# Applying five of the layer norms on VectorE instead of ScalarE, from mean and scale

## The diff under test

The normalizations of the four mixer blocks and of the last attention block leave ScalarE's program. VectorE's program applies them at the same steps of the schedules, as (x - mean) * rstd, from `mv` and `rstd`, after the power alone. GpSimd still computes `shift`. The norms "e", "f" and the first three "a" stay on ScalarE.

```diff
@@ scalar engine @@
             mix_schedule(..., t2=lambda b: rms_hi(1, b), up=relu,
-                         norm=lambda b: ln_norm(("m", b)), tl=xt_out, route_act=routing_act)
+                         tl=xt_out, route_act=routing_act)
...
-            ln_norm(("a", LAST))
             share_schedule(...)
@@ vector engine @@
+            def ln_norm(n):
+                dve.wait_ge(ln_pw, 2 * n_rank[n] + 1)
+                for t in range(TT):
+                    x = xt[:, n[1] * TT + t, 0:D]
+                    ins = nc.vector.tensor_scalar(x, x, mv[:, t, 0:1], rstd[:, t:t + 1], ALU.subtract, ALU.mult)
+                ins.then_inc(ln_x, 1)
...
             mix_schedule(...,
-                         stats=lambda b: mix_stats(b),
+                         stats=lambda b: mix_stats(b), norm=lambda b: ln_norm(("m", b)),
                          route=route_start, route_more=route_more, rank=ranks, slot=slot_rows, msum=mask_sum)
...
             ln_stats(("a", LAST))
+            ln_norm(("a", LAST))
```

More of the change, by code:

```diff
@@ L806, in _ @@
                          proj=in_out, conv=conv_act, prod=y_high, x1=lambda b: squares(1, b),
-                         t2=lambda b: rms_hi(1, b), up=relu, norm=lambda b: ln_norm(("m", b)), tl=xt_out, route_act=routing_act)
+                         t2=lambda b: rms_hi(1, b), up=relu, tl=xt_out, route_act=routing_act)
             def tile_x(layer, j):
```

## What the kernel has to compute

```python
def _layernorm(x, axis=-1, eps=1e-05):
    m = jnp.mean(x, axis=axis, keepdims=True)
    v = jnp.var(x, axis=axis, keepdims=True)
    return (x - m) / jnp.sqrt(v + eps)

x = _layernorm(x + mixer(x))        # norm "m"
x = _layernorm(x + moe(x))          # norm "e"
x = _layernorm(x + attention(x))    # norm "a"
x = _layernorm(x + moe2(x))         # norm "f"
```

## Where the time went without the edit

| | |
|---|---|
| median of 3 runs | 1482.99 us |
| lowest, highest | 1476.64, 1487.77 us |
| the profiled execution: time, span | 1482.19 us, 1480.4 us |
| granted TensorE clock, mean of the span | 0.94 |
| busy: PE, DVE, ACT, POOL | 1291.0, 875.4, 663.6, 607.9 us |

### Profiler output for the unedited kernel

The page is one execution under the profiler, slowest core; times in us unless marked ns, Lnnn a source line. Parts: engine busy times, 40 slices in busy tenths (PEclk is TensorE's granted clock), DMA queues, the critical chain, the costliest instruction groups (busy, mean ns, idle before and its releaser), DMA issues.

```text
span 1480.4 us, 23078 instructions
## 1 busy us (share of the span) xinstructions
PE 1291.0 (87%) x7316; PEld 1035.0 (70%) x7316; DVE 875.4 (59%) x2521; ACT 663.6 (45%) x1673; POOL 607.9 (41%) x596
## 2 busy tenths in 40 slices
PE   4798867189999999599999999989996789999995
PEld 3687766146555565499989899988996666666674
DVE  4556654335544544278778888888785444444443
ACT  5535522034433343256656666655664223333332
POOL 0421634756666675300021203412314327776743
PEclk9899988589999999799999999999998899999998
DMA  4100101569999897400010100100101149999966
GB/s 126 47 1 1 50 21 61 204 239 354 357 344 359 316 351 267 149 1 1 1 29 3 39 1 29 63 9 23 38 12 48 53 143 323 327 331 323 330 224 211
DMA packets 75239, 215.10 MB, mean 145 GB/s; under 512 B 13936, under 2 KB 35056, under 8 KB 75120
## 3 DMA queue, kind: packets, MB, share of 16 engines
q1 hardware_dynamic: 50160, 147.25, 27.8%
q0 software_dynamic: 22848, 64.28, 13.0%
q10 hardware_dynamic: 2112, 2.10, 0.4%
HBM read 170.97 MB, written 42.60 MB: 144 GB/s over the span
## 4 chain that ended last, share of the span: by engine, by line
PE 50%; POOL 14%; issue 13%; DVE 11%; DMA 6%; ACT 5%; POOLq 0%; SPq 0%; ACTq 0%; DVEq 0%
PE ps L468 27%; PE ps L1560 9%; PE ps L1583 5%; DMA xg<-xs,xix 4%; POOL xs L605 4%; POOL ys L623 4%; POOL xg L617 4%; PE ps L1646 3%; PE ps L1549 2%; PE ps L1572 1%; ACT pr L875 1%; DVE cacc L1011 1%; DVE smx L1298 1%; DVE bst L1041 1%; POOL yl L594 1%
## 5 line engine op out<-in xcount | busy, mean ns | idle before, releaser
L1560 PE MATMUL ps<-wg,xts 128*128 128x448 f32 (+1 forms) x696 | 297.0, 509 | 0.3 <-issue 0.3
L617 POOL DMA_INDIRECT xg<-xs,xix x174 | 167.4, 962 | 67.4 <-issue 53.3
L1583 PE MATMUL ps<-wg,ats 112*128 112x256 f32 (+1 forms) x696 | 191.0, 397 | 2.0 <-DVE ats L1238 1.0
L1583 PEld LDWEIGHTS ps<-wg,ats 112*128 112x128 f32 (+1 forms) x696 | 118.6, 190 | 97.2 <-DVE ats L1238 87.6
L575 POOL TENSOR_TENSOR rstd<-vin,half_c 128x4 f32<-128x4 f32 x16 | 16.4, 1022 | 379.7 <-DVE neg L1053 379.7
L605 POOL DMA_INDIRECT xs<-xt,slots x128 | 130.1, 1016 | 99.7 <-DVE slots L1137 62.6
L1238 DVE COPY ats<-ps 112x256 f32<-112x256 f32 (+1 forms) x174 | 73.5, 422 | 142.9 <-PE ps L1572 142.9
L623 POOL DMA_INDIRECT ys<-pl,yix x116 | 117.7, 1015 | 78.2 <-ACT pl L836 38.1
L821 ACT ACTIVATE sg<-ps 128x224 f32<-128x224 f32 (+1 forms) x174 | 59.0, 339 | 184.4 <-PE ps L1560 184.4
L875 ACT ACTIVATE pr<-ps,smx 128x256 f32<-128x256 f32 x256 | 117.4, 477 | 3.1 <-DVE smx L1300 3.0
L1560 PEld LDWEIGHTS ps<-wg,xts 128*128 128x128 f32 x696 | 106.4, 193 | 1.6 <-issue 1.3
(11 more groups left out here) (258 smaller groups left out, 3614.4 us busy)
## 6 DMA issues: line engine op xcount, KB each, us to landing
wg<-in_moe SPq DMA_DIRECT2D x95, 704.0 KB, 6.2
wg<-in_moe SPq DMA_DIRECT2D x79, 608.0 KB, 5.6
pl<-ys SPq DMA_DIRECT2D x18, 512.0 KB, 3.8
wg<-ys SPq DMA_DIRECT2D x14, 512.0 KB, 6.3
pl<-in_w_att SPq DMA_DIRECT2D x10, 512.0 KB, 7.7
mraw<-in_w_mix SPq DMA_DIRECT2D x7, 512.0 KB, 4.4
xg<-xs,xix POOLq DMA_INDIRECT x174, 5.2
xt<-in_x SPq DMA_DIRECT2D x4, 512.0 KB, 5.9
```

The costliest lines, as they stand in the source:

```text
L617: pool.indirect_dma_start(xg[g % NX][:].bitcast(U32), None, xs, bass.IndirectOffsetOnAxis(ap=xix[:, j:j + 1], axis=0)).then_inc(xg_in[g % ...
L1560: mm = nc.tensor.matmul(ps[:, 2 + g % 2, 0:n], xts[g % 2][:, c], wg[g % NW][:, c * n:(c + 1) * n], start=c == 0, stop=c == DC - 1, skip_gr ...
L1583: mm = nc.tensor.matmul(ps[:, 6 + g % 2, 0:D], ats[g % 2][0:n, k], wg[g % NW][0:n, o + k * D:o + (k + 1) * D], start=k == 0, stop=k == 1, ...
```

## Forecast, written ahead of the run

The prediction took a relay between engines, not one engine's busy time, to bound the kernel where the change acts. Two gains of 1.3 us summed to 2.6 us, giving 1480 us, between 1474 and 1486.

## Measured

Run time stayed within half a per cent, down by 0.45%.

| | before | after |
|---|---|---|
| median of 19 runs each | 1480.91 us | 1474.82 us |
| lowest, highest | 1474.4, 1488.51 us | 1468.78, 1480.07 us |
| the profiled execution: time, span | 1482.19, 1480.4 us | 1470.92, 1469.1 us |

The ratio is 0.9955, 95% interval 0.9939 to 0.9972: 4.1 to 9.0 us less. The three runs known before the forecast, with a median of 1482.99 us, are among the 19. The two profiled executions differ by 11.3 us, more than the medians do; so the gain has to be read from single stretches.

What follows compares the result with a forecast made beforehand.

Steps and rivals of the forecast that it cites:

- The sum: Whole kernel: 2 x 1.3 = 2.6 us gained, from the second mixer block and the last attention norm, 0.2% of the span.
- The wait that bounds the second block: Second mixer block: TensorE idles 4.59 us for ScalarE's norm; VectorE ends it at 117.4 instead of 118.7, 1.3 us earlier.
- The cost: Moved norms on VectorE: four 128x256 normalizations estimated at 1.41 us, the time of the four statistics of the same shape.
- the last attention norm: Last attention norm: the subtraction behind it starts about 1.3 us earlier, and that reaches the last scatter and the gathers.
- The failed step: Third mixer block: 1.3 us should be absorbed inside TensorE's wait of up to 3.7 us for GpSimd's low halves of y.
- The fourth block: Fourth mixer block: VectorE is free for the norm later than ScalarE was, so no gain is counted.
- the norm behind it: Behind the last mixer block: GpSimd's scatters set the time, so no gain is counted.
- The way to the other side: Two blocks: VectorE's queue delays convolution taps and low halves by 1.4 us; with nothing gained, about 2.8 us more, 1486 us.

## Review

### Why the prediction came out as it did

The change made the kernel 0.45% faster, 1480.91 to 1474.82 us (ratio 0.9955, 0.9939 to 0.9972). The main cause: in the second and third mixer block, where TensorE waits for the norm before it transposes the tokens for the routing, the norm's turn now comes earlier, right behind VectorE's low halves, where ScalarE had three evictions queued ahead of it. TensorE's wait falls from 4.59 to 3.12 us and from 4.58 to 3.40, and the two blocks take 1.77 and 1.62 us less. With only the mixer's norms moved the kernel took 1476.49 us, ratio 0.9964; with the same work on VectorE but its turn put behind the 2.3 us of convolution taps the two blocks were longer than before, and the ratio was 0.9998.

The forecast was 1480 us, between 1474 and 1486, within 1% at 0.95: the time and the class hold, near the lower edge. That the time lies inside is owed to the width of the range and not to the sum, and so to luck. The sum, 2.6 us, was too small: the interval of the ratio says 4.1 to 9.0. It was also taken from 1482.99 us, the median of three runs, 2 us above that of 19. Point by point:

- The wait that bounds the second block, TensorE idle for 4.59 us until ScalarE's norm, was read rightly. The gain there was put at 1.3 us. TensorE starts 116.92 - 113.67 = 3.25 us behind ScalarE's casts, with which the block's stretch opens, instead of 4.71, that is 1.46 us earlier, and the block is 1.77 us shorter.
- The cost was sized rightly, but for the third block: four normalizations at 1.4 us by the nearest row; they took 1.37 us in the second and fourth block, 1.66 in the third, and 1.53 and 1.52 at the last mixer norm and the last attention norm. Why the third block's took longer is not shown.
- The failed step: the third block was given nothing, since its 1.3 us were said to lie inside TensorE's wait of up to 3.7 us for GpSimd's low halves of y. That wait is not there. The row was a sum over 20 to 256 us, and both of its waits stand ahead of the first block's first residual sum, where TensorE's timeline of the kernel before has them:

```profile
49.53 0.39 PE L468 MATMUL ps<-mixh,yh 128*128 128x256 f32 x1 [3.69 <-POOL yl L594]
...
53.08 0.58 PE L468 MATMUL ps<-mixh,yh 128*128 128x256 f32 x1 [1.49 <-POOL yl L594]
```

  What TensorE waits for in the third block is the norm, 4.58 us before and 3.40 after. It starts 1.19 us earlier behind the casts, nothing absorbs that, and the block gave 1.62 us; where the other 0.4 us come from is not shown.
- The fourth block was rightly given nothing: from its first residual sum to the last one, four of the seven traces lie between 49.87 and 49.99 us and the whole change's is 49.50, 0.37 us below before. So was the norm behind it: from the last residual sum to the first gather it took 50.39 us before and 50.25 after.
- At the last attention norm 1.3 us were forecast and 1.40 measured, from the residual sum to the first subtraction of the shared expert. That this reaches the last scatter, as forecast, the traces show: counted from that residual sum it starts 2.5 us earlier with this norm alone on VectorE, which is more than the 1.40, and why is not shown. To the end of the execution 1.2 us are left in that trace. The measured time doesn't resolve it: with this norm alone on VectorE the ratio was 1.0002 (0.9982 to 1.0021), which allows a gain of 2.7 us and also none.
- The way to the other side, VectorE's taps held up by 1.4 us with 2.8 us lost in two blocks, is real and was priced too high. ScalarE's silu now waits 0.94 us for the taps in the second block, which is the new bound there; the block is shorter all the same.

Two blocks and the last norm make 1.77 + 1.62 + 1.40 = 4.8 us, inside the interval. What is left up to the medians' 6.1 us is not explained; single executions can't settle it, since the stretch from the first gather to the last attention residual sum, which the change doesn't touch, took between 830.7 and 835.2 us in the seven traces, 835.2 in the one before and 830.7 in the one after. That is 4.5 of the 11.3 us by which those two executions differ.

That ScalarE was relieved is not the cause: with four instructions of the old shape put back into its queue at three places, for nobody to wait on, the ratio was 0.9956. Nor is the engine itself the whole of it: with all norms on ScalarE, but the mixer's moved ahead of the three evictions, the mixer was 2.28 us shorter, against 3.76 with the change. The remaining 1.48 us go with the engine: behind ScalarE's early norm the evictions came late, and TensorE stopped a second time, for 0.72 us in the second block, for the silu of the gate. That this and VectorE's 1.37 us against ScalarE's 2.08 make up all of it is argued, not shown.

Two rivals that no kernel was made for can be judged from the traces. One is TensorE's clock, since behind its idle time the granted clock fell to the lower level in most of them. Over the second block it was 0.97 before and 0.97 after, and the block is 1.77 us shorter; over the third it was 0.90 before and 0.89 with only the mixer norms moved, and the block went from 33.35 to 31.74 us. So the clock is not the cause of these gains. The other is that VectorE waits for the power alone, ScalarE for power and shift. In the mixer ScalarE's norm stood idle for the shift only once, for 10.7 us at the last block, behind which nothing was gained; in the second and third block it started without idle time. At the last attention norm the two are not told apart: ScalarE started 0.31 us behind the power, VectorE 0.04 us.

### What to carry to other kernels

Here a short step that others wait for cost what stood ahead of it in its engine's queue, more than its own duration; look for the queue where its turn comes first, and ask what it then pushes back. Before a gain is written off against a wait, find that wait in the timeline of the very stretch: a total over a long window doesn't say where it stands. And a change of a few microseconds in 1480 is best shown by the stretch it touches, repeated over several traces, while two whole executions differ by more than that through stretches nobody touched.

### What the runs showed of the hardware

TensorE's clock behind the idle time did not follow the length of that time alone. In the whole change and in the kernel with the mixer's norms only, TensorE was idle for the same 3.12 us in the second block. The windows of 117 to 121 us (length, then busy time of PE, PEld, DVE, ACT, POOL, granted clock, DMA share, GB/s), first of the whole change:

```profile
117.00:121.00 4.00, 4.00 (x14) 3.18 (x15) 2.75 (x5) 2.30 (x4) 0.57 (x1) 0.59 0.00 0
```

and of the kernel with the mixer's norms only:

```profile
117.00:121.00 4.00, 3.32 (x17) 2.78 (x18) 3.39 (x6) 1.86 (x4) 0.00 (x0) 1.00 0.00 0
```

The granted clock was 0.59, mostly its lower level of 1.2 GHz, in the one and the full 2.4 GHz in the other. Yet the stretch of the second block took 50.43 and 50.42 us: there the first relu stood behind VectorE's taps, and the faster matmuls only waited. In a third trace the lower level may not have been free: with four instructions put back into ScalarE's queue TensorE was idle for 3.11 us, its transposes then took 1.12 us instead of 0.66, the relu waited 0.28 us for TensorE, and the block took 51.04 us; how much of that is the clock's is not shown. The Trainium skill, "TensorE: Matmul & The Clock Gate", Part 1, states that the number of matmuls that run at the lower level when a kernel starts varies from run to run; inside the kernel, behind an idle time of one length, these two traces vary likewise, with 14 matmuls in the window at a granted clock of 0.59 and 17 at the full one.

A normalization of 128x256 took 402 to 407 ns on VectorE at minimum and median, and 583 to 588 ns on ScalarE. The Trainium skill, "VectorE: DVE Perf Modes", gives a tensor_scalar on fp32 in SBUF two elements per cycle and 1227 ns for 2048 elements ("The perf-mode tier table") and VectorE a clock of 0.96 GHz ("The TRN2 errata — SBUF-src ops pay a fixed extra latency per instruction"); an estimate from these for 256 elements is 1227 - 896 / 0.96 = 294 ns. The trace's 402 ns is above it by more than a third, so a single instruction of this form, with a mean and a scale by partition, did not show that speed here. Four in a row took 1.37 us, which puts their starts 0.32 us apart; what rate the engine ran at inside them is not shown.
